# TensorE's order behind the keys, and ScalarE's order of copies and table load, in a fused GNN, attention and expert kernel

## The edit

TensorE's steps between the keys and the hidden product are put in another order: keys, values, queries, projection, spread in place of keys, queries, spread, values, projection. ScalarE copies the values and loads the silu table (silu_table is a one-column silu whose only use is to load it) ahead of copying the spread roots (rrms_out), which stood ahead of both. The list for the last turns isn't touched.

```diff
@@ ScalarE
-                            ("D", numerators), ("D", flat_out), ("C", rsumT_out), ("C", ln2_out), ("Z", norm_1), ("A", rrms_out), ("B", v_out),
-                            ("A", silu_table), ("C", x2_squares), ("A", silus_1), ("A", silus_2)],
+                            ("D", numerators), ("D", flat_out), ("C", rsumT_out), ("C", ln2_out), ("Z", norm_1), ("B", v_out), ("A", silu_table),
+                            ("A", rrms_out), ("C", x2_squares), ("A", silus_1), ("A", silus_2)],
@@ TensorE
-                           ("B", keys), ("B", queries), ("A", spread), ("Bc", values), ("Ca", project),
+                           ("B", keys), ("Bc", values), ("B", queries), ("Ca", project), ("A", spread),
```

## The computation

```python
x1 = x + (silu(rmsnorm(adj_eps @ layernorm(x) @ W1 + b1)) @ W2 + b2)
z = layernorm(x1); h = rmsnorm(z, ln1_w)
q, k, v = rope(h @ wq.T), rope(h @ wk.T), h @ wv.T           # 4 heads, 2 key/value heads
y = softmax(causal(q @ k.T / sqrt(32))) @ v
x2 = z + y @ wo.T
flat = rmsnorm(x2, ln2_w)
gates = top2(softmax(flat @ router_w.T)), normalised
out = x1 + x2 + sum over the chosen e of gate * ((silu(flat @ w1[e].T) * (flat @ w3[e].T)) @ w2[e].T)
```

## Baseline

| what | value |
|---|---|
| time, median of 3 (lowest to highest) | 1393.7 us (1393.68 to 1393.77) |
| the profiled execution, its own time | 1398.17 us |
| its span | 1396.3 us |
| granted TensorE clock, mean | 0.98 |
| busy from 100 to 600 us: PE, DVE, ACT, POOL | 480.95, 450.09, 450.80, 409.88 of 500 us |
| waited from 100 to 600 us: VectorE's L882 for the projection | 12.5 us in 22 times |
| waited there: ScalarE's silus (L579) for L818 | 25.9 us in 21 times |

### One profiled run, no edit

The page is one execution under the profiler, slowest core; times in us unless marked ns, Lnnn a source line. Parts: engine busy times, 40 slices in busy tenths (PEclk is TensorE's granted clock), DMA queues, the critical chain, the costliest instruction groups (busy, mean ns, idle before and its releaser), DMA issues.

```text
span 1396.3 us, 43923 instructions
## 1 busy us (share of the span) xinstructions
PE 1314.2 (94%) x11268; PEld 1094.1 (78%) x11301; DVE 943.1 (68%) x3210; ACT 1096.3 (79%) x2987; POOL 1030.5 (74%) x1178
## 2 busy tenths in 40 slices
PE   6999999999999999999998299999999999999996
PEld 4676666666666676766665199999999999999996
DVE  4789899999898999998988344444444444444443
ACT  2798989898988898989898277777777777777774
POOL 3378888888877888888886657777777677777775
PEclk9999999999999999999999599999999999999998
DMA  2721111111111112111111244444444544444443
GB/s 103 243 61 62 53 61 53 63 51 63 51 63 44 66 49 65 55 61 53 61 40 38 70 60 62 64 61 61 64 62 63 75 61 62 63 62 61 61 64 37
DMA packets 124181, 89.88 MB, mean 64 GB/s; under 512 B 17264, under 2 KB 111088, under 8 KB 123888
## 3 DMA queue, kind: packets, MB, share of 16 engines
q0 software_dynamic: 47072, 35.03, 18.3%
q1 hardware_dynamic: 76208, 53.23, 13.1%
q10 hardware_dynamic: 864, 1.19, 0.2%
HBM read 41.75 MB, written 47.64 MB: 64 GB/s over the span
## 4 chain that ended last, share of the span: by engine, by line
PE 59%; DVE 17%; issue 12%; POOL 4%; ACT 3%; SPq 2%; DVEq 1%; DMA 1%; ACTq 0%; POOLq 0%
PE pb L1347 13%; PE pb L1352 12%; PE pa L1360 6%; PE pb L1360 6%; PE pb L1240 4%; DVE neg_max L930 3%; DVE hid L818 3%; PE pb L1288 2%; PE pb L1235 2%; PE pa L1369 2%; PE pa L1175 2%; PE pa L1186 2%; POOL sorted L509 2%; PE pb L1249 2%; ACT probs L609 1%
## 5 line engine op out<-in xcount | busy, mean ns | idle before, releaser
L534 POOL DMA_INDIRECT out<-rope_q,token x270 | 420.1, 1556 | 167.9 <-issue 125.9
L697 ACT ACTIVATE hid<-w13e,attention_pack 128x768 f32 x270 | 252.4, 935 | 137.8 <-issue 132.8
L1097 DVE TENSOR_TENSOR probsT<-pb,probsT 128x384 f32<-128x384 f32 x270 | 150.5, 557 | 285.0 <-ACT probsT L712 269.7
L509 POOL DMA_INDIRECT sorted<-rows,slot x248 | 248.7, 1003 | 88.8 <-issue 86.5
L1347 PE MATMUL pb<-tokT,hid 128*128 128x128 f32 x1620 | 229.7, 278 | 1.2 <-ACT tokT L704 1.0
L1352 PE MATMUL pb<-tokT,hid 128*128 128x128 f32 x1620 | 226.2, 276 | 0.0
L1347 PEld LDWEIGHTS pb<-tokT,hid 128*128 128x128 f32 x1620 | 203.6, 193 | 6.2 <-issue 2.2
L1352 PEld LDWEIGHTS pb<-tokT,hid 128*128 128x128 f32 x1620 | 203.9, 193 | 0.0
L609 ACT ACTIVATE probs<-pb,neg_max 128x128 f32<-128x128 f32 x512 | 182.2, 405 | 0.4
L712 ACT ACTIVATE probsT<-pb 128x384 f32<-128x384 f32 x270 | 127.2, 471 | 2.2 <-PE pb L1347 2.2
L609 ACT ACTIVATION_READ_ACCUMULATOR probs<-pb,neg_max 128x1 f32 x512 | 125.4, 245 | 0.0
(11 more groups left out here) (207 smaller groups left out, 2716.6 us busy)
## 6 DMA issues: line engine op xcount, KB each, us to landing
probs<-sorted SPq DMA_DIRECT2D x270, 66.0 KB, 2.0
xs<-in_x SPq DMA_DIRECT2D x32, 256.0 KB, 2.6
adj_in<-in_adj SPq DMA_DIRECT2D x32, 256.0 KB, 2.9
out<-xs SPq DMA_DIRECT2D x32, 256.0 KB, 2.2
out<-rope_q,token POOLq DMA_INDIRECT x270, 3.3
sorted<-rows,slot POOLq DMA_INDIRECT x248, 2.3
w13e<-in_w13e SPq DMA_DIRECT2D x1, 3072.0 KB, 12.8
out<-zero_rows SPq DMA_DIRECT2D x1, 2048.0 KB, 22.1
```

Source lines behind the costliest of these rows:

```text
L509: pool.indirect_dma_start(t["sorted"][:], bass.IndirectOffsetOnAxis(ap=slot_of(d)[:, n, k:k + 1], axis=0), rows_of(d)[:, n, :], None).then ...
L534: pool.indirect_dma_start(t["out"][:], bass.IndirectOffsetOnAxis(ap=token[:, u:u + 1], axis=0), expert_out[:, u, :], None, compute_op=ALU. ...
L697: act.activation(w13[:, u % 2, :], w13e[:, bass.ds(expert, 1), :].rearrange("p e n -> p (e n)"), ACT.Copy, scale=norm2[:, 0:1]).then_inc(S ...
L1097: dve.tensor_tensor(hhT[:, u % 2, :], pb[2 + u % 2][:, 0:HID_WIDE], act_g[:, u % 2, :], ALU.mult).then_inc(S("hh_done"), 1)
```

## Measured

The kernel now needs 0.71% more time.

The changed kernel takes 1404.05 us (median of 6 runs, 1403.16 to 1405.12) against 1393.72 us before on the same chip: a ratio of 1.0071, 95% interval 1.006 to 1.0081. It is slower by 10.3 us.

A forecast was written before the change was run, and what follows sets the result against it. VectorE was taken to set the pace behind the hidden product; a 0.28 us stall less 0.08 us makes the first L818 0.20 us later, over some 31 turns +6 us, taken only in part: 1398 us, range 1390 to 1402.

The forecast's parts named there:

- the stall: On TensorE, values directly behind keys waits for yT: product starts at 358.31 against 358.02, about 0.28 us a turn.
- Direction and place: Values stalls TensorE up to the hidden product, so the first L818 starts 0.20 us later a turn; slower 0.53.
- The credit of 0.08 us a turn: At the first L818 on VectorE: earlier x2 leaves only the hidden product to wait for, 0.08 us less a turn.
- The sum: At the first L818: 0.28 - 0.08 = 0.20 us later, times some 31 turns, +6 us, of which a part was taken.
- ScalarE's half: On ScalarE, the table load (1.28 us) moves into a gap; silus wait for L818 anyway, so it was given nothing.
- The strongest counter-case: On TensorE, yT comes early enough that values never stalls; earlier x2 helps GpSimd and ScalarE; near 1390 us; faster 0.27.

## Looking back

### Why the prediction was right and wrong

The main cause of the measured 10.3 us is one semaphore wait on TensorE. The values' product shares its PSUM bank with the one that yT is computed from, and directly behind the keys it reaches that bank before VectorE has finished yT. With the product sent to another bank, so that this wait goes away, and with both engines' orders left as changed, the kernel took 1393.86 us and not 1404.05, against 1393.36 for the kernel before. Where the wait stayed, so did the loss: with spread put back ahead of the projection the kernel took 1403.76 us, and with TensorE's new order but ScalarE's old one 1406.06 us.

The steps that failed are terms of the sum. A gain of 0.08 us a turn from the earlier x2 was taken off, where none was measured; the stall was put at 0.28 us, where it measured 0.33; and 0.07 us a turn had no term. Together they make 0.40 us a turn in place of 0.20.

Point by point:

- **Direction and place: right.** The prediction said that the values, put behind the keys, would stall on yT, that everything up to the hidden product would shift, and that the first L818 behind it would start later. In the trace the values start 1.20 us behind the keys in place of 0.94, the hidden product at 5.25 in place of 4.92, and L818 at 6.42 in place of 6.08.
- **The stall: slightly undersized.** It was put at 0.28 us a turn, of which 0.11 for weights that aren't loaded ahead. Measured are 0.26 us of later start and 0.07 us of a longer product, 0.33 together. (The terms as they stood, 358.14 + 0.06 + 0.11 - 358.02, make 0.29.) The product starts about 0.14 us after yT's end, where I had taken 0.06 from another wait. The weight load starts 0.11 us ahead of the product in the kernel before (360.07 and 360.18) and only 0.03 us ahead of it after the change (363.57 and 363.60). The Trainium skill says in "TensorE: Matmul & The Clock Gate", section "Step-by-step: what each phase is for", that TensorE pulls weight loads ahead of running matmuls. The traces agree: the longer lead is seen where the product before was still running, and after the wait none was.
- **The credit of 0.08 us a turn: this step failed.** The prediction took L818 to be held back by x2 and the logits alone, and the hidden product to have been ready 0.08 us sooner. With the wait for yT removed, x2 started 0.44 us earlier than before, the hidden product at the same 4.92 us, and L818 at exactly 6.08 us behind the keys as before. Product and logits were both just in time: L818 starts 0.14 to 0.16 us after the product's end where it waits for it, not 0.06, and in the kernel before this distance was 0.14 us already. So nothing of the earlier x2 could be gained.
- **The last 0.07 us a turn: missing from the sum.** L818 runs four times a turn. Between its first and its third the shift grows from 0.34 to 0.42 us, because the instruction ahead of the third, which writes chosen (L981), takes 0.29 us in place of 0.22. With spread put back ahead of the projection it took 0.23, the shift stayed at 0.34, and a turn took 23.42 us. The turns' length shows this part; the whole times, 1404.05 and 1403.76 us, are too close to show it. What goes with it is told in the last section.
- **The sum.** 0.28 - 0.08 = 0.20 us a turn was forecast, 6 us in all, then cut to 4.3 (1398 us) on the argument that the modelled ends overstate the stall. They didn't. Measured are 0.33 + 0.07 = 0.40 us, with no credit, and 0.40 to 0.41 from the turns' length. It is twice the forecast, and 1404.05 us lies 2 us above the range's upper end of 1402.
- **ScalarE's half: the value right, the reason only in part.** It was given nothing, since ScalarE's silus wait for L818 anyway. With TensorE's new order alone the turn took 23.49 us, with both halves 23.48. But with TensorE's alone ScalarE worked through from the roots' copy to the last silu and waited for no L818: it set the pace there, by some 0.07 us a turn. That this equals what the longer chosen costs in the changed kernel is luck. Without TensorE's half it is a loss of 18.6 us (1411.96 against 1393.36), as the roots' copy then stands behind the table load and L818 waits for it.
- **The strongest counter-case**, that values never stalls and the time goes to 1390 us, is also answered: without the stall the time was 1393.86 us. The earlier x2 gave no measurable gain further down the line either.

### What to carry to other kernels

An idle gap in front of an instruction is worth only the distance to the next thing that the same engine will wait for. Here a gap of 0.54 us in front of x2 was worth nothing, since L818, four instructions on, needs a product that ended 0.14 us before L818 started, and 0.14 to 0.16 us is what lies between the two even where VectorE does nothing but wait. Before a step is moved up in an in-order queue, look which producer its first wait names and when that one ends: a wait for yT that cost nothing three products later stalled the queue by 0.26 us, and every later step with it. And where two producers arrive within 0.1 us of each other, count no gain from speeding up one of them.

### What the runs showed of the hardware that was not expected

The instruction that writes chosen (L981, VectorE, two inputs) takes 0.29 to 0.30 us in most turns of the changed kernel and 0.22 to 0.23 us in others, with the same data sizes. In the changed kernel, all engines around one such place:

```profile
371.93 0.29 DVE L981 TENSOR_TENSOR chosen<-routing_pack,order 128x64 bf16<-128x64 f32 x1
371.96 0.96 POOL L509 DMA_INDIRECT sorted<-rows,slot  x1 [0.30 <-issue]
372.14 0.74 DVE L818 SCALAR_TENSOR_TENSOR hid<-pa,early_pack,rrms_cols 128x512 f32<-128x512 f32 x1
```

and in the run without the wait for yT, in a turn that took 23.07 us and not 23.14:

```profile
390.06 0.23 DVE L981 TENSOR_TENSOR chosen<-routing_pack,order 128x64 bf16<-128x64 f32 x1
390.11 1.01 POOL L509 DMA_INDIRECT sorted<-rows,slot  x1 [0.30 <-issue]
390.20 1.40 DVE L818 SCALAR_TENSOR_TENSOR hid<-pa,early_pack,rrms_cols 128x512 f32<-128x512 f32 x2
```

In the first, L818 starts 0.21 us behind chosen, in the second 0.14. In the changed kernel and in the run without the wait for yT, every chosen of the longer form (0.28 to 0.30 us) has the issue of a scatter on GpSimd starting 0.030 to 0.045 us after it. Where that start comes 0.046 to 0.051 us after it, chosen takes 0.22 or 0.23 us, and GpSimd's issue takes 1.01 us in place of 0.96. So within a few hundredths of a microsecond it is either VectorE's instruction that is 0.07 us longer or GpSimd's that is 0.05 us longer. (With ScalarE's order alone two turns had it start within 0.01 us, and chosen took 0.26 us.) In the kernel before, and in the runs with spread ahead of the projection or with TensorE's order alone, the issue starts 0.52 us earlier in most turns and runs across chosen, and chosen takes 0.22 or 0.23 us in every turn. In the run without the wait, turns with the long form took 23.13 to 23.15 us and those with the short form 23.06 or 23.07. So the length goes with the moment at which the other engine's instruction starts, and an overlap alone doesn't bring it. That the one causes the other was not tried by an experiment of its own.
